# Three cuts by range of src in the last 16 chunks, and another order of prologue, clears and x loads, in a graph layer

### What is the reference?

```python
h = jnp.maximum(_layernorm(x, axis=-1), 0.0)
x = x + ref(h, edge_attr_20, edge_weight, src, dst, ...)

def ref(x, f_ij, rcut_ij, idx_i, idx_j, ...):        # idx_i = src, idx_j = dst
    h = x @ W_in2f
    Wij = ssp(f_ij @ W_f1 + b_f1) @ W_f2 + b_f2      # ssp(t) = softplus(t) - log 2
    Wij = Wij * rcut_ij[:, None]
    x_ij = h[idx_j] * Wij
    agg = jax.ops.segment_sum(x_ij, idx_i, num_segments=n_atoms)
    return ssp(agg @ W_o1 + b_o1) @ W_o2 + b_o2
```

### What was edited?

- The last 16 chunks are ordered by three cuts instead of one: `src` below block 18, 41 and 66. These blocks are final after 37, 41 and 45 chunks. SyncE waits for each cut just before it asks for the first block beyond it, and for all 49 chunks before block 66.
- After the first 16 x blocks, 4 x loads are issued ahead of the first `agg` loads instead of 13. The other 17 are issued between the dense blocks.
- TensorE adds the output bias for the first 26 dense blocks (12 before), GpSimd for the rest.
- Prologue: the edge attributes are loaded earlier. Each of the 16 pieces of `paid` has its own output tile (two tiles in turn before), and one clear is issued after each second piece (after each piece before). VectorE's bias and column work stands later, between the pieces. The first transpose and filter product stand in the middle of the pieces.
- Clears: 18 up to the end of the prologue, then two per chunk. Before there were 16, then 12 paced by the gathers, then two per chunk.
- Scratch tiles begin at chunk 23 of `rows_io` (30 before), so the gather of chunk 23 waits for their last use.

```diff
-PACED = 4
 CLEARS = 2
-assert PACED * GROUP < ZBLOCKS <= (PACED + 2 * CLEARS) * GROUP
+CLEARS_FIRST = 18
...
-LOW_BLOCKS = 14
-LOW_NODES = LOW_BLOCKS * ROWS
-LOW_CHUNKS = NATURAL + PART // TPC
-EARLY = LOW_BLOCKS - 2
+LOWS = (18, 41, 66)
+CUTS = len(LOWS)
+CUT_CHUNKS = [NATURAL + (k + 1) * PART // TPC for k in range(CUTS)]
+EARLY_GROUPS = 2
...
-SCRATCH = 30
+SCRATCH = 23
+PLACES = 4
...
+X_AHEAD = 4
+XLATER = XFIRST + XEDGE + XWORK + XSPARE + 4
+XSTEP = 4
...
-assert PART % TPC == 0 and 3 * FIELDS <= PAY <= ONE and LOW_BLOCKS % ASLOTS == 0 and LOW_BLOCKS == BGROUP
+EARLY = EARLY_GROUPS * BGROUP - 2
+
+assert PART % TPC == 0 and 3 * FIELDS <= PAY <= ONE and CUTS < TPC
...
-        place = [scratch(TPC * CHUNK, dt=BF16).rearrange("p (i c) -> p i c", i=TPC) for _ in range(2)]
-        pay_out = [scratch(CHUNK, dt=BF16) for _ in range(2)]
+        place = [scratch(TPC * CHUNK, dt=BF16).rearrange("p (i c) -> p i c", i=TPC) for _ in range(PLACES)]
...
+        pay_out = [tile[:, k * CHUNK // 2 : (k + 1) * CHUNK // 2].bitcast(BF16) for tile in act2 for k in range(2)]
+        pay_out += [spare_sb[:, k * CHUNK // 2 : (k + 1) * CHUNK // 2].bitcast(BF16) for k in range(2 * BLOCK // CHUNK)]
+        pay_out += [scratch(CHUNK, dt=BF16) for _ in range(PART - len(pay_out))]
...
@@ -326,21 +332,21 @@
             load_rows(src_rows, src, s_src)
             sp.wait_ge(s_init, 3)
             load_rows(weight_rows, edge_weight, s_wts)
+            sp.wait_ge(s_init, 5)
+            by_quad = edge_attr[0:full_edges, :].rearrange("(n q i) k -> q n (i k)", q=P, i=TPC)
+            sp.dma_start(feats[:, 0:full, :], by_quad).then_inc(s_feat, 16)
+            sp.dma_start(feats[0 : TAIL // TPC, full, :], edge_attr[full_edges:EDGES, :].rearrange("(q i) k -> q (i k)", i=TPC)).then_inc(s_feat, 16)
             sp.wait_ge(s_prep, 2)
             sp.wait_ge(s_quad, 1)
             for tile, v in ((bo1_rows, b_o1), (b1_rows, b_f1), (b2_rows, b_f2), (bo2_rows, b_o2)):
...
-            by_quad = edge_attr[0:full_edges, :].rearrange("(n q i) k -> q n (i k)", q=P, i=TPC)
-            sp.dma_start(feats[:, 0:full, :], by_quad).then_inc(s_feat, 16)
-            sp.dma_start(feats[0 : TAIL // TPC, full, :], edge_attr[full_edges:EDGES, :].rearrange("(q i) k -> q (i k)", i=TPC)).then_inc(s_feat, 16)
             sp.wait_ge(s_prep, 4)
             sp.dma_start(src_padded[:, :], src_rows[0:CHUNKS, :]).then_inc(s_pad, 16)
             sp.wait_ge(s_pad, 16)
...
             for n in range(PART):
                 sp.wait_ge(paid_sb, n + 1)
-                sp.dma_start(paid[n, :, :], pay_out[n % 2][0:PAY, :]).then_inc(paid_out[n % 2], 16)
-                clear(n)
-            for k in range(2):
-                sp.wait_ge(paid_out[k], 16 * (PART // 2))
+                sp.dma_start(paid[n, :, :], pay_out[n][0:PAY, :]).then_inc(paid_out, 16)
+                if n % 2:
+                    clear(n // 2)
+            sp.wait_ge(paid_out, 16 * PART)
             for j in range(TPC):
                 by_field = paid[:, 3 * RBF : 3 * FIELDS, j * P : (j + 1) * P]
                 sp.dma_start(met[j * PART : (j + 1) * PART, :].rearrange("n (r c) -> n r c", c=P), by_field).then_inc(s_met, 16)
-
-            def paced_clear(n):
-                sp.wait_ge(gathered[n % GROUP], (n // GROUP + 1) * (16 * TPC))
-                clear(n)
...
             sp.wait_ge(s_vals, 1)
             sp.dma_start(src_padded[NATURAL:CHUNKS, :].rearrange("n (j c) -> (n j) c", c=P), src_moved).then_inc(s_moved, 16)
-            for n in range(PART, 3 * GROUP):
-                paced_clear(n)
-            for n in range(GROUP, 2 * GROUP):
+            for zb in range(PART // 2, CLEARS_FIRST):
+                clear(zb)
+            for n in range(GROUP, NATURAL - 1):
                 next_src(n)
-                paced_clear(n + 2 * GROUP)
-            for n in range(2 * GROUP, 4 * GROUP):
-                next_src(n)
-                first = PACED * GROUP + (n - 2 * GROUP) * CLEARS
+                first = CLEARS_FIRST + (n - GROUP) * CLEARS
                 for zb in range(first, min(first + CLEARS, ZBLOCKS)):
                     clear(zb)
             sp.wait_ge(s_moved, 16)
-            for n in range(4 * GROUP, CHUNKS):
+            for n in range(NATURAL - 1, CHUNKS):
                 next_src(n)
                 if n > NATURAL:
                     load_feats(n - 1)
...
-            for m in range(XFIRST, XFIRST + len(x_more)):
-                load_x(m, m)
-            rows_left = list(range(XFIRST + len(x_more), XSLOTS))
+            waiting = list(range(XFIRST, XSLOTS))
+
+            def fill_next():
+                m = waiting.pop(0)
+                if m < XFIRST + len(x_more):
+                    load_x(m, m)
+                else:
+                    load_x_over_rows(m, m - len(x_more))
+
+            for _ in range(X_AHEAD):
+                fill_next()
...
+            def low_final(k):
+                low_done = sp.value_load(needed[0:1, k : k + 1], min_val=16 * CUT_CHUNKS[k], max_val=16 * CHUNKS)
+                for j in range(TPC):
+                    sp.wait_ge(scattered[j], low_done)
+
             def more_agg(upto):
                 nonlocal asked
                 while asked < min(upto, BLOCKS):
+                    if asked in LOWS:
+                        k = LOWS.index(asked) + 1
+                        if k < CUTS:
+                            low_final(k)
+                        else:
+                            while waiting:
+                                fill_next()
+                            sp.wait_ge(agg_done, 1)
                     sp.wait_ge(z2_ps, 2 * (asked - ASLOTS) + 2)
                     load_agg(asked, asked % ASLOTS)
                     asked += 1
 
             sp.wait_ge(s_zero, 16 * (ZBLOCKS + 1))
             sp.wait_ge(s_need, 1)
-            low_done = sp.value_load(needed[0:1, 0:1], min_val=16 * LOW_CHUNKS, max_val=16 * CHUNKS)
-            for j in range(TPC):
-                sp.wait_ge(scattered[j], low_done)
+            low_final(0)
             for m in range(ASLOTS):
                 load_agg(m, m)
-            for m in range(EARLY):
-                more_agg(min(m + ASLOTS + 1, LOW_BLOCKS))
-                store(m)
-                sent += 1
-                refill(refills(m))
-                if m % 2:
-                    load_x_over_rows(rows_left[0], rows_left[0] - len(x_more))
-                    rows_left.pop(0)
-            more_agg(LOW_BLOCKS)
-            for m in rows_left:
-                load_x_over_rows(m, m - len(x_more))
-            sp.wait_ge(agg_done, 1)
-            for m in range(EARLY, BLOCKS):
-                more_agg(m + ASLOTS + 1)
+            for m in range(BLOCKS):
+                if m < LOWS[-1] - 2 and LOWS[-1] <= m + ASLOTS:
+                    more_agg(LOWS[-1])
+                else:
+                    more_agg(m + ASLOTS + 1)
                 while sent <= m - min(HELD, max(0, m - BLOCKS // 2) // 6):
                     store(sent)
                     sent += 1
                 refill(refills(m))
+                if waiting and (waiting[0] < XLATER or m % XSTEP == 1):
+                    fill_next()
             assert late == LATE
...
             def evac_paid(n):
                 act.wait_ge(paid_ps, n + 1)
-                if n >= 2:
-                    act.wait_ge(paid_out[n % 2], 16 * (n // 2))
-                act.activation(pay_out[n % 2][0:PAY, :], bank[n % 2][0:PAY, :], ACT.Copy).then_inc(paid_sb, 1)
+                act.activation(pay_out[n][0:PAY, :], bank[3 + n % 2][0:PAY, :], ACT.Copy).then_inc(paid_sb, 1)
...
-            for n in range(PART):
+            for n in range(PART // 2):
                 evac_paid(n)
             act.wait_ge(s_init, 9)
             copy_feats(0)
             evac_featT(0)
             copy_feats(1)
             exp_1(0, first=True)
+            for n in range(PART // 2, PART):
+                evac_paid(n)
             act.wait_ge(ln_step, LN_STEPS)
...
-                    mm = pe.matmul(bank[n % 2][0:PAY, :], pay[:, n * TPC + i, :], place[n % 2][:, i, :], start=i == 0, stop=i == TPC - 1)
+                    mm = pe.matmul(bank[3 + n % 2][0:PAY, :], pay[:, n * TPC + i, :], place[n % PLACES][:, i, :], start=i == 0, stop=i == TPC - 1)
                 mm.then_inc(paid_ps, 1)
+                if n == PART // 2:
+                    pe.wait_ge(s_par, 16 * 11)
+                    pe.wait_ge(s_init, 14)
+                    pe.wait_ge(s_prep, 5)
+                    transpose_feats(0)
+                    filter_1(0, first=True)
             pe.wait_ge(paid_sb, PART)
-            pe.wait_ge(s_par, 16 * 11)
-            pe.wait_ge(s_init, 14)
             pe.wait_ge(s_prep, 6)
-            transpose_feats(0)
-            filter_1(0, first=True)
...
-            with pe.Fori(1, BGROUPS) as group:
-                for u in range(HGROUP):
-                    transpose_agg(group * HGROUP + u, u, group)
```

(156 more changed lines are left out.)

### What does the profiler show before the change?

How to read it: one execution, slowest core, us unless ns; L and a number is a source line. 1 busy time by engine, 2 the same in 40 slices (tenths; PEclk the granted TensorE clock), 3 DMA queues, 4 the chain that set the end, 5 groups by cost and what they waited for, 6 DMA issues and landing times.

```text
span 940.1 us, 17472 instructions
## 1 busy us (share of the span) xinstructions
PE 726.0 (77%) x5277; PEld 633.7 (67%) x5331; DVE 636.7 (68%) x2043; ACT 520.8 (55%) x988; POOL 701.6 (75%) x492
## 2 busy tenths in 40 slices
PE   1344899997998998988999926912988888888885
PEld 1112788886887887876777716912977777888885
DVE  5864777776776867767866623810977777777776
ACT  0312566553554564554665505811977777878784
POOL 7777777777738888888887887678999996555540
PEclk9965999998998999998999977965999999999998
DMA  5699687786754544554559589997999999999997
GB/s 161 207 388 390 216 294 249 296 316 251 298 180 59 70 63 53 84 79 66 79 74 334 100 247 349 340 360 195 366 418 419 420 419 420 419 420 420 418 420 302
DMA packets 102003, 250.56 MB, mean 267 GB/s; under 512 B 19226, under 2 KB 48361, under 8 KB 95678
## 3 DMA queue, kind: packets, MB, share of 16 engines
q1 hardware_dynamic: 67454, 224.34, 62.2%
q0 software_dynamic: 34496, 25.72, 18.0%
HBM read 132.80 MB, written 117.20 MB: 266 GB/s over the span
## 4 chain that ended last, share of the span: by engine, by line
DMA 35%; PE 33%; ACT 10%; issue 8%; DVE 5%; POOL 5%; SPq 2%; ACTq 1%; DVEq 0%; POOLq 0%
DMA agg_in_sb<-agg 20%; PE bank L690 11%; DMA agg<-rows_io,agg_idx 10%; PE bank L739 5%; POOL agg L525 5%; PE bank L727 5%; DMA paid<-rows_io 4%; PE bank L677 3%; ACT work_sb L602 3%; PE bank L826 3%; ACT work_sb L576 2%; ACT work_sb L580 2%; PE bank L716 2%; PE ps_mask L690 2%; PE bank L683 1%
## 5 line engine op out<-in xcount | busy, mean ns | idle before, releaser
L525 POOL DMA_INDIRECT agg<-rows_io,agg_idx x196 | 304.6, 1554 | 85.1 <-issue 53.4
L513 POOL DMA_INDIRECT rows_io<-in_x_dram,dst_idx x196 | 193.0, 985 | 61.3 <-issue 59.4
L1156 DVE SCALAR_TENSOR_TENSOR act<-act,bank 128x512 f32<-128x512 f32 x196 | 134.8, 688 | 132.1 <-ACT act L653 127.6
L648 ACT ACTIVATE act<-bank,ln 128x512 f32<-128x512 f32 x196 | 134.9, 688 | 126.2 <-PE bank L826 122.7
L826 PE MATMUL bank<-ident,agg_in_sb 128*128 128x128 f32 x784 | 122.2, 280 | 101.5 <-DMA agg_in_sb<-agg 101.5
L826 PEld LDWEIGHTS bank<-ident,agg_in_sb 128*128 128x128 f32 x784 | 91.7, 143 | 111.0 <-issue 66.4
L690 PE MATMUL bank<-wo,act 128*128 128x128 f32 x1176 | 156.5, 276 | 1.5 <-DVE act L1156 1.2
L536 POOL TENSOR_TENSOR rows_io<-rows_io,bo_rows 128x1024 f32<-128x1024 f32 x52 | 121.9, 2400 | 44.1 <-DMA rows_io<-in_x_dram 41.9
L690 PEld LDWEIGHTS bank<-wo,act 128*128 128x128 f32 x1176 | 145.5, 193 | 1.2 <-issue 0.4
L653 ACT ACTIVATE act<-act,half 128x512 f32<-128x512 f32 x196 | 139.5, 712 | 0.0
L716 PE MATMUL bank<-work_sb 128*128 128x512 f32 (+3 forms) x392 | 118.6, 446 | 0.4 <-DVE work_sb L1015 0.4
(11 more groups left out here) (159 smaller groups left out, 1174.9 us busy)
## 6 DMA issues: line engine op xcount, KB each, us to landing
agg<-agg_in_sb SPq DMA_DIRECT2D x49, 1024.0 KB
agg_in_sb<-agg SPq DMA_DIRECT2D x98, 512.0 KB, 15.0
rows_io<-in_x_dram SPq DMA_DIRECT2D x64, 512.0 KB, 14.6
out_dram<-rows_io SPq DMA_DIRECT2D x64, 512.0 KB, 14.3
edge_sb<-src_padded SPq DMA_DIRECT2D x49, 256.0 KB, 3.6
edge_sb<-in_x_dram SPq DMA_DIRECT2D x21, 512.0 KB, 13.5
out_dram<-edge_sb SPq DMA_DIRECT2D x20, 512.0 KB, 13.1
work_sb<-in_x_dram SPq DMA_DIRECT2D x10, 512.0 KB, 14.3
```

The costliest lines, as they stand in the source:

```text
L513: gp.indirect_dma_start(rows_io[:, t * D : (t + 1) * D], None, x[:, :], bass.IndirectOffsetOnAxis(dst_idx[:, t : t + 1], 0)).then_inc(gath ...
L525: gp.indirect_dma_start(agg[:, :], bass.IndirectOffsetOnAxis(agg_idx[:, t : t + 1], 0), rows_io[:, t * D : (t + 1) * D], None, compute_op= ...
L648: act.activation(act2[u % RING][:, :], ps_z2[u % RING][:, :], ACT.Exp, bias=ln2[:, :]).then_inc(exp2, 1)
L1156: dve.scalar_tensor_tensor(act2[k][:, :], act2[k][:, :], LOG_CAP, ps_z2[k][:, :], ALU.min, ALU.max).then_inc(act2_sb, 1)
```

### How fast was the old version?

| | |
|---|---|
| time, median of 3 runs | 944.41 us (943.9 to 945.1) |
| time of the profiled execution | 941.95 us |
| its span, first to last instruction | 940.1 us |
| busy: PE, DVE, ACT, POOL | 726.0, 636.7, 520.8, 701.6 us |
| moved by DMA | 250.56 MB, mean 267 GB/s |
| HBM read, written | 132.80 MB, 117.20 MB |
| granted TensorE clock, mean | 0.927 |

### What was expected?

The prediction took the kernel from 550 us on to be bound by its DMA engines. It summed 8 (idle DMA) + 13 (earlier start) + 4 (x loads) = 25 us, so 944 - 25 gives 919 us, 8 times in 10 between 908 and 932.

### What happened to the run time?

Run time went down by 3.2%.

| | before | after |
|---|---|---|
| median | 944.7 us (943.9 to 945.1, 4 runs) | 914.69 us (913.13 to 916.2, 4 runs) |
| ratio to before, 95% interval | | 0.9683 [0.9664, 0.9702] |
| span of the profiled execution | 940.1 us | 914.4 us |
| busy: PE, DVE, ACT, POOL | 726.0, 636.7, 520.8, 701.6 us | 739.2, 637.8, 520.3, 670.9 us |
| moved by DMA | 250.56 MB | 250.61 MB |

The kernel computes the same result and moves practically the same bytes in 30 us less. What changed is when GpSimd and the DMA engines get work.

What follows compares the result with a forecast made beforehand.

Steps and rivals of the forecast that it cites:

- all scatters shift by 14 us: Before the dense stage: clears end about two chunks sooner, GpSimd's first scatter loses its 14.3 us wait; 13 us counted.
- Idle DMA engines at the end of the scatters, 8 us: Dense stage, 635 to 655 us: blocks released at 41 and 45 chunks always leave a transfer to issue, saving 8 us.
- The premise that the stage is bound by DMA: From 550 us the DMA engines are fully loaded; releasing blocks in turn saves only the time in which they idle.
- The prologue, first chunks 15 to 20 us earlier: Prologue, 42 to 87 us: 16 output tiles and half the clears start chunks and end the compute stage 15-20 us earlier.
- the four left and the idle engines before chunk 37 may give 4 us: Before the first agg load: nine of 13 x loads move into the dense stage; four left and idle engines save 4 us.

### Why the prediction came out right, and which step failed

The forecast was 919 us (908 to 932), the measurement 914.69 us. The direction, the size and the kind of cause (an earlier start of the dense stage and no idle DMA engines at the end of the scatters) were right; one term had the wrong sign. In the profiled executions the first `agg` load comes 15.9 us earlier, and from there to the end it takes 9.8 us less. That the time still fell close to the forecast is in part luck: a term of 4 us saved was one of 5 us lost, and about 8 of the 30 us come from parts that were not tried alone or from how the parts work together.

- **The main cause: the scatters start earlier, by the order of the clears.** The forecast: the first scatter no longer waits 14.3 us for the last clear, so all scatters shift by 14 us, and the dense stage starts 13 us earlier. The first scatter moved from 272.3 to 260.2 us, 12.1 us, and the first `agg` load from 555.2 to 539.3 us. This order of clears alone, put into the kernel before, took it from 944.3 to 931.5 us (12.9 us less, by ratio). In the changed kernel, clears begun four and five chunks later put the first scatter 6.9 and 22.6 us later and cost 7.9 and 24.1 us, so a start as late as before would cost about 13 us (an estimate between the two); the time from the first `agg` load to the end hardly changed, 374.0 to 375.1 us. That is the largest single part of the 30 us that the runs show.
- **Idle DMA engines at the end of the scatters, 8 us, to be saved by three cuts.** The idle stretch is gone as forecast, but the cuts share it with the clears, whose order alone halved it (8.7 to 4.3 us). With one cut instead of three the kernel took 921.4 us, 6.4 us more. TensorE then waited 25.4 us in one piece, the DMA engines stayed loaded through nearly all of it, and just behind it they lost only about 4 us. The premise that the stage is bound by DMA held: blocks released in turn end a long wait of TensorE that was worth little.
- **The prologue, first chunks 15 to 20 us earlier.** VectorE's first step on chunk 0 came 28.0 us earlier and the compute stage ended 19.8 us earlier. The 8 us between them were lost on the way, where VectorE's idle time before its row statistics grew from 19.6 to 31.6 us, part of it waits for gathered rows; why is open. With two tiles for the pieces of `paid` and a clear after each, the kernel took 921.2 us: 7.4 us more, for a first step 12.7 us later and a compute stage that ended 13.8 us later. So the tiles and clears give less than half of the 28.0 us. Of their 13.8 us, 9.4 us fall into the wait for the 37th chunk's scatter in the changed kernel, and the first `agg` load moved by only 4.6 us.
- **The failed step: "the four left and the idle engines before chunk 37 may give 4 us".** The forecast counted four x loads instead of 13 before the first `agg` load as a gain. With 13 issued first again, the changed kernel took 909.9 us, 5.0 us less. The compute stage ends 12 us before chunk 37 is scattered, four loads fill only part of that, and from 535 to 540 us the DMA engines ran at a share of 0.39. Moving the loads behind the wait opened the hole. The change would be better without this part.
- **What was missed: a scatter is work for the DMA engines too.** The sum counted only the start of the stage and the idle time. A chunk scattered before the first `agg` load is one less in the dense stage. This is why the order of clears alone gained 12.9 us without loading the first block any earlier (555.6 against 555.2 us): 37 scatters were left after that load instead of 45. In the changed kernel, whose dense stage itself starts earlier, 48 are left, so there the same shift pays as an earlier start and does not come on top of it.

The parts do not add up independently. Taken out of the changed kernel one by one, the order of clears (about 13 us, estimated), the tiles and clears of the prologue (7.4) and two of the cuts (6.4), less the x loads (5.0), make about 22 of the 30 us. The clears alone gave 12.9 us; with all of the change but the tiles and clears of the prologue it was 22.6 us; the whole gave 29.9 us, and 34.9 us with the old order of x loads. The bias of 14 more blocks on TensorE, the earlier load of the edge attributes and 18 blocks instead of 14 in the first cut were not tried alone, nor was the rest of the new prologue order, so their share of the 30 us stays open.

### What carries over to other kernels?

When a stage is bound by transfers, count what it must move and what work was left for it, not the longest wait of the compute engine: a 25 us wait of TensorE cost 6 us here, and nine loads placed behind one semaphore wait instead of ahead of it, in an in-order queue, cost 5 us. Put transfers that need nothing ahead of a wait, enough of them to last until it ends. And look for the setup work (here the clears) that holds the first step of a long serial chain: scatters that started 12 us earlier moved the end by about 13.

### What did the runs show of the hardware?

The scatters keep the DMA engines busy far beyond their bytes. From 515 to 520 us of the changed kernel, with hardly anything else under way, the share was 0.42 at 38 GB/s, whereas the plain transfers of 700 to 800 us reach 1.03 at 419 GB/s. One chunk of scatters takes 7.4 us (four times 1.86 us between issues), hence about 7.4 x 0.42 = 3.1 us of DMA time at a share of one. This is an estimate, and by it the two chunks that the order of clears alone took out of the dense stage (37 scatters left instead of 45) spare it about 6 us; with the 4.3 us of the hole that makes most of the 10.2 us by which that stage became shorter (384.9 to 374.7 us). The Trainium skill, page "DMA: Bandwidth & Descriptors", section "Bandwidth", states that "Transfers under 64 KB are descriptor-dominated"; each of these scatters moves 64 KB in 128 rows, just at the edge of that rule. The low rate at a high share points the same way, though no run here separates the size of the rows from the addition that the scatters make.

Where scatters and plain transfers run together, the full share reads 1.11 at 342 to 360 GB/s, and 1.03 at 419 GB/s without scatters. So GB/s alone would have suggested idle engines from 560 to 640 us of the changed kernel (356 to 361 GB/s) where there are none (share 1.11).
